# One value product for the last key tile: a padded tile of four keys with its three precision terms on different partitions

### What is the reference?

```python
def _L1_xattn_ref(x, context, Wq, Wkv, Wo, ln_g, ln_b):   # 16 heads of 64
    ctx = _layernorm(context, ln_g, ln_b)
    q = x @ Wq
    k, v = jnp.split(ctx @ Wkv, 2, axis=-1)
    q, k, v = map(split_heads, (q, k, v))
    sim = jnp.einsum('bhid,bhjd->bhij', q, k) * scale
    attn = jax.nn.softmax(sim, axis=-1)
    out = jnp.einsum('bhij,bhjd->bhid', attn, v)
    return merge_heads(out) @ Wo
...
x = x + jnp.tanh(g_xattn[0]) * _L0_xattn_ref(_layernorm(x), ctx_1024, ...)
x = x + jnp.tanh(g_ffn[0]) * _L0_ffn_ref(_layernorm(x), ...)
x = x + jnp.tanh(g_xattn[1]) * _L1_xattn_ref(_layernorm(x), ctx_1024, ...)
x = x + jnp.tanh(g_ffn[1]) * _L1_ffn_ref(_layernorm(x), ...)
```

### Which lines change?

Four rows of the last tile are copied by DMA to partitions 0 to 3, 32 to 35 and 64 to 67 of a zeroed tile, `tail`, which is then transposed in place of the old last tile. In step 40 of the first group VectorE overwrites partitions 32 to 63 of the high part with the low part of the rows. In the last step of each group ScalarE writes the rounded exponentials as float16, VectorE overwrites partitions 64 to 95 with the low part of the exponentials, and one value product takes all three terms. The low parts of these last steps go to VectorE in all groups (before, in one of five); the steps in which GpSimd splits the next weights follow the list of VectorE's steps.

```diff
+        k.tail = k.sb("tail_rows", [P, 2, D], FP16)
+        k.tail_ready = k.sem("tail_ready")
...
+        pool.memset(k.tail[:, :, :], 0.0).then_inc(self.mask_ready, 1)
...
             for g in range(G):
-                lo, hi = GT * g, min(GT * g + GT, UT)
+                lo, hi = GT * g, min(GT * g + GT, FULL)
                 sp.wait_ge(nl_ready, hi)
...
+            sp.wait_ge(nl_ready, UT)
+            sp.wait_ge(opening.mask_ready, 2)
+            turned = 16 * (G - len(opening.HEAD))
+            sp.wait_ge(opening.landed, turned)
+            for part in range(3):
+                sp.dma_start(k.tail[32 * part:32 * part + TAIL, :, :], k.n_rows[P - TAIL:P, FULL, :, :]).then_inc(opening.landed, 16)
+            sp.wait_ge(opening.landed, turned + 16 * 3)
+            sp.dma_start_transpose(k.n_t[:, FULL, :, :], k.tail[:, :, :].rearrange("p a d -> p (a d)")).then_inc(k.n_turned, 16)
             sp.wait_ge(joins.sum_ps, 1)
...
+    TAIL_STEP = 40
+    TERM = {"rows lo": slice(32, 64), "exps lo": slice(64, 96)}
+
+    def tail_exps(u, w):
+        return eh[:, u % R, 0:w].bitcast(FP16)
+
+    def tail_low(eng, u, w):
+        at = TERM["exps lo"]
+        low = tail_exps(u, w)[at]
+        return eng.tensor_tensor(low, e[at, u % R, 0:w], low, ALU.subtract)
...
-        return u >= UT and u % DVE_EVERY == DVE_EVERY - 1
+        return u % UT == UT - 1 or u >= UT and u % DVE_EVERY == DVE_EVERY - 1
...
-                        ins = pe.matmul(o[:, at:at + TAIL], q, k.n_t[:, FULL, 0, P - TAIL:P], start=True, stop=True)
+                        ins = pe.matmul(o[:, at:at + TAIL], q, k.n_t[:, FULL, 0, 0:TAIL], start=True, stop=True)
...
+                if j == UT - 1:
+                    pe.wait_ge(k.tail_ready, 1)
+                    pe.wait_ge(high_exp, u + 1)
+                    pe.wait_ge(dve_low, lows_till(u))
+                    pe.matmul(o, k.tail[:, 0, :], tail_exps(u, w), start=False, stop=True).then_inc(pv_done, 1)
+                    return
...
-                pe.matmul(o, k.n_rows[:, j, 0, :], el[:, q, 0:w], start=False, stop=j == UT - 1).then_inc(pv_done, 1)
+                pe.matmul(o, k.n_rows[:, j, 0, :], el[:, q, 0:w], start=False, stop=False).then_inc(pv_done, 1)
...
-            pe.wait_ge(k.n_turned, 16 * G)
+            pe.wait_ge(k.n_turned, 16 * (G + 1))
...
-                act.activation(eh[:, u % R, 0:w], ps[:, u % NSB, 0:w], ACT.Exp).then_inc(high_exp, 1)
+                act.activation(tail_exps(u, w) if j == UT - 1 else eh[:, u % R, 0:w], ps[:, u % NSB, 0:w], ACT.Exp).then_inc(high_exp, 1)
...
-                    dve.tensor_tensor(el[:, q, 0:w], e[:, q, 0:w], eh[:, q, 0:w], ALU.subtract).then_inc(dve_low, 1)
+                    if u % UT == UT - 1:
+                        tail_low(dve, u, w).then_inc(dve_low, 1)
+                    else:
+                        dve.tensor_tensor(el[:, q, 0:w], e[:, q, 0:w], eh[:, q, 0:w], ALU.subtract).then_inc(dve_low, 1)
...
+                if u == TAIL_STEP:
+                    at = TERM["rows lo"]
+                    dve.wait_ge(k.n_turned, 16 * (G + 1))
+                    dve.tensor_copy(k.tail[at, 0, :], k.tail[at, 1, :]).then_inc(k.tail_ready, 1)
```

More of the change, by code:

```diff
@@ L1336, in __init__ @@
         self.inner, self.h, self.ht = (k.sb(f"f0_{n}", [P, 2, 512], FP32, scope) for n in ("inner", "h", "h_t"))
-        self.up_ready, self.in_ready, self.h_ready, self.turned, self.ht_ready, self.down_done, self.cw_ready = (
-            k.sem(f"f0_{n}") for n in ("up", "in", "h", "turned", "ht", "down", "cw"))
+        self.up_ready, self.in_ready, self.h_ready, self.turned, self.ht_ready, self.down_done = (
+            k.sem(f"f0_{n}") for n in ("up", "in", "h", "turned", "ht", "down"))
     def cols(self, g):
```

### What does the profiler show before the change?

The page is one execution under the profiler, slowest core; times in us unless marked ns, Lnnn a source line. Parts: engine busy times, 40 slices in busy tenths (PEclk is TensorE's granted clock), DMA queues, the critical chain, the costliest instruction groups (busy, mean ns, idle before and its releaser), DMA issues. The chain is left out here.

```text
span 801.6 us, 17080 instructions; the slowest of 8 cores (800.8 to 801.6 us)
## 1 busy us (share of the span) xinstructions
PE 782.9 (98%) x6066; PEld 474.0 (59%) x6066; DVE 535.3 (67%) x1159; ACT 601.1 (75%) x1287; POOL 522.4 (65%) x610
## 2 busy tenths in 40 slices
PE   8999999998999999999999899999999999999998
PEld 3677677755777777545555676555444444444448
DVE  6998877667777777599984596874665466521124
ACT  4788787666888886699995677678667766788863
POOL 3987877625888887268860076556667767788830
DMA  8611112200111224210000000330000000000000
GB/s 202 145 28 27 29 28 21 32 1 2 27 28 28 21 22 136 65 42 1 2 1 0 1 2 23 137 124 36 0 2 1 1 1 0 1 1 1 1 1 5
DMA packets 36084, 24.56 MB, mean 31 GB/s; under 512 B 25888, under 2 KB 34848, under 8 KB 35104
## 3 DMA queue, kind: packets, MB, share of 16 engines
q1 hardware_dynamic: 36000, 23.48, 12.6%
HBM read 17.25 MB, written 0.07 MB: 22 GB/s over the span
## 5 line engine op out<-in xcount | busy, mean ns | idle before, releaser
L1863 POOL TENSOR_TENSOR x_exps_lo<-x_exps,x_exps_hi 128x512 f16<-128x512 f32 (+2 forms) x204 | 188.0, 929 | 126.9 <-ACT x_exps L1846 100.7
L1139 POOL TENSOR_TENSOR slot_exps_lo<-slot_exps 128x1024 f16<-128x1024 f32 (+1 forms) x102 | 189.0, 1853 | 59.6 <-ACT slot_exps L1047 59.3
L1172 DVE TENSOR_REDUCE slot_mx<-ps 128x1 f32<-128x1024 f32 x153 | 186.6, 1219 | 14.4 <-PE ps L872 12.9
L1845 ACT ACTIVATE x_exps_hi<-ps 128x512 bf16<-128x512 f32 (+2 forms) x255 | 131.0, 514 | 77.6 <-PE ps L1774 74.2
L1047 ACT ACTIVATE slot_exps<-ps,slot_nb 128x1024 f32<-128x1024 f32 x153 | 168.7, 1103 | 4.9 <-DVE slot_nb L1175 3.6
L1894 DVE TENSOR_REDUCE run_max<-ps 128x1 f32<-128x512 f32 (+1 forms) x208 | 130.1, 665 | 44.7 <-PE ps L1746 43.1
L1846 ACT ACTIVATE x_exps<-ps 128x512 f32<-128x512 f32 (+2 forms) x255 | 129.7, 509 | 0.0
L870 PE MATMUL ps<-slot_qh,ctx_rms_t 128*128 128x512 f16 x302 | 114.5, 379 | 2.8 <-ACT slot_exps L1047 2.5
L871 PE MATMUL ps<-slot_ql,ctx_rms_t 128*128 128x512 f16 x302 | 114.5, 379 | 0.0
L872 PE MATMUL ps<-slot_qh,ctx_rms_t 128*128 128x512 f16 x302 | 114.5, 379 | 0.0
L1053 ACT ACTIVATE slot_vh<-ctx_rows,slot_rec 128x129 f16<-128x129 f32 x153 | 61.2, 400 | 55.5 <-DVE slot_rec L1183 54.6
(11 more groups left out here) (274 smaller groups left out, 1293.8 us busy)
## 6 DMA issues: line engine op xcount, KB each, us to landing
ffn_w<-in_ffn_w SPq DMA_DIRECT2D x4, 1536.0 KB, 8.2
ffn_w<-in_ffn_w SPq DMA_DIRECT2D x1, 2176.0 KB, 11.6
ffn_w<-in_ffn_w SPq DMA_DIRECT2D x1, 2048.0 KB, 9.1
ctx_rows<-in_ctx SPq DMA_DIRECT2D x2, 512.0 KB, 7.9
ctx_rows<-in_ctx SPq DMA_DIRECT2D x1, 1024.0 KB, 9.6
ctx_rows<-in_ctx SPq DMA_DIRECT2D x1, 896.0 KB, 10.8
ffn_w<-in_wv_t SPq DMA_DIRECT2D x1, 512.0 KB, 7.6
ffn_w<-in_wo SPq DMA_DIRECT2D x1, 512.0 KB, 9.3
```

The lines of the kernel that those rows point to most:

```text
L1139: pool.tensor_tensor(el[:, q, at], e[:, q, at], top(e[:, q, at]), ALU.subtract).then_inc(el_ready, 1)
L1172: m_chain(dve.tensor_reduce(mx[:, q, :], ps[:, b:b + 2, :], AX.XY, ALU.max))
L1845: act.activation(eh[:, u % R, 0:w], ps[:, u % NSB, 0:w], ACT.Exp).then_inc(high_exp, 1)
L1863: pool.tensor_tensor(el[:, q, 0:w], e[:, q, 0:w], eh[:, q, 0:w], ALU.subtract).then_inc(pool_low, 1)
```

### How fast was the old version?

| what | value |
|---|---|
| time, median of 3 runs | 804.47 us (803.74 to 804.71) |
| the profiled execution's own time | 803.47 us |
| its span on the slowest core | 801.6 us |
| TensorE products, busy | 782.9 us (98%) |
| ScalarE | 601.1 us (75%) |
| VectorE | 535.3 us (67%) |
| GpSimd | 522.4 us (65%) |
| granted TensorE clock, all cores | 1.00 |
| one value product of the low part (line 1786), 255 of them | 85.8 us, 337 ns mean |

### Did it help?

Run time stayed within half a per cent, down by 0.28%.

The changed kernel took 802.12 us against 804.40 us, a ratio of 0.9972 with an interval of 0.9960 to 0.9983: faster by 2.3 us, and by 1.4 us at the least by that interval. In the repeat of the change, in the kernel before beside it and in the run with eight added waits, some cores ran at a lower granted clock (0.996, and 0.964 on two cores of the run with waits), so of the repeat the ratio counts, and of the run with waits only the end of the span.

A forecast was written before the change was run, and what follows sets the result against it. The prediction took TensorE, without idle time at full clock, to set the pace where the change acts. Its terms, 0.32 + 2 x 0.42 + 0.5 = 1.66 us saved, led to 802.8 us, within 802.2 to 804.0.

The forecast's parts named there:

- The price of a product: Value products of each head group's last step: 0.212 us per 512 columns, two removed, 0.42 us per 512-column group.
- The first group: Last step of the 128-column head group: paced by VectorE's maxima, so removing two products counted as nothing.
- The last group: End of the last head group: VectorE, not GpSimd, makes the low part, so the product starts about 0.5 us sooner.
- The steps as a whole: All head groups' last steps together: 0.32 + 2 x 0.42 + 0.5 = 1.66 us saved.
- The price of the preparation: Copies and transpose ahead of the first feed-forward's weights on the DMA queue: no cost, some 80 us of slack.
- The step that failed: Whole kernel: the 1.66 us saved in the steps carried over to the time, giving 802.8 us.
- The feared side: Last steps: single product waits for its low part, four times 1 us, giving 806.8 us; slower by over 0.2%: chance 0.04.

The follow-up runs named there:

- second measurement: The changed kernel run again unaltered, beside new runs of the kernel before: 803.54 us against 806.23 us, ratio 0.9978 (0.9966 to 0.9990).

### Why the direction was right and the size was not

**The main cause.** The kernel is faster because TensorE, which sets the pace of the cross attention, makes ten products less, two in the last step of each of five head groups. With that step cut to one product in the kernel before (the two low terms left out), and nothing else changed, it took 802.44 us against 803.96 us, a ratio of 0.9981 (0.9972 to 0.9990); with two products of zeros put back into the changed kernel it took 803.73 us, a ratio of 0.9996 (0.9987 to 1.0005) to before. Moving the low parts of the last steps to VectorE alone gave 803.75 us, the preparation of the tile alone 804.32 us.

**The price of a product was right.** The forecast took 0.212 us for one product of 512 columns, and so, for the two that go, 0.32 us in the group of 384 columns and 0.42 us in each of two groups of 512. Each group has 51 steps, and the scores run three steps ahead of the values. On core 5, from the third score product of step 104 to that of step 155, which holds the end of the group of 384 columns, the time fell from 77.77 to 77.45 us, by 0.32; from there to step 206 by 0.47; from there to step 254 by 0.44. Only four keys were ever in this tile, and each of its products cost as much as one of 128 keys. The tail product, with twelve rows that are not zero, is followed after 0.22 us like a full one. The Trainium skill, "TensorE: Matmul & The Clock Gate", section "Why this matters for your kernels", states that a single product over 32 rows takes as long as one over 128. No run here has a product over fewer than 128 rows; what the trace shows is that rows of zeros save no time.

**The first group was counted as nothing, and gave 0.12 us.** The forecast put its first group, 128 columns wide, at nothing, because VectorE's search for the next group's key maxima paces it. It does, with VectorE busy for all of the 5 us from 475 to 480 us, but only up to step 36; the last step of the group is step 50, and there TensorE has no idle time. Third score products of steps 53 and 104, the kernel before and then after:

```profile
489.96 0.33 PE L1774 MATMUL ps<-q_shifted_hi,ctx_ln_t 128*128 128x384 f16 x1
...
551.14 0.38 PE L1774 MATMUL ps<-q_shifted_hi,ctx_ln_t 128*128 128x512 f16 x1
```

```profile
489.87 0.33 PE L1795 MATMUL ps<-q_shifted_hi,ctx_ln_t 128*128 128x384 f16 x1
...
550.93 0.38 PE L1795 MATMUL ps<-q_shifted_hi,ctx_ln_t 128*128 128x512 f16 x1
```

The distance is 61.18 us before and 61.06 after. The two removed products of the first group stand between these points.

**The last group was read rightly, and was 0.08 us smaller.** The forecast gave it 0.5 us: GpSimd's queue of low parts holds back the last product, and VectorE would free it sooner. From the last score product to the last value product it took 2.84 us before and 2.42 after, 0.42 less. The forecast let the product start at the moment the low part ends; it started 0.15 us later. Neither part of the change does all of it alone. With the product count alone the single product waited 0.61 us for GpSimd and came 2.94 us after the last score; with the low part moved alone the last product came 2.59 us after it. So the last group is the one place where the parts of the change need each other.

**The steps as a whole** gave 1.77 us (312.94 to 311.17) where 1.66 was forecast.

**The price of the preparation was missed.** The forecast let the three copies and the transpose that fill the new tile fall into slack, at no cost, and so they did where it looked: the second load of the weights still landed at 343.5 us for a first use at 427. But from the store of the output to the end of the span it became 0.36 us longer, 2.33 instead of 1.97 us, on every core. With the preparation alone it was 2.32 us, with eight idle waits alone in SyncE's program 2.20 us. The store lands 1.6 us after its issue in all of these kernels, so the growth stands behind its landing. How SyncE's longer program delays the end was not settled.

**The step that failed is the last one, from the microseconds saved to the time.** The forecast took its 1.66 us from 804.47 us as if the time were a span, and got 802.8 us; 802.12 us was measured. Two things were wrong in this step, and they may overlap.

First, the part of the time that no trace shows is not constant. By the traces a core gains 1.77 - 0.36 = 1.4 us, and averaged over all cores the span fell from 801.1 to 799.7 us. The time fell by 2.28 us in the first measurement and by about 1.8 us in the second, so by these spans 0.9 and 0.4 us of the gain lie outside the span. The time less the span of the slowest core is 1.70 us on the mean for the changed kernel, and 1.71 in the second measurement; for the kernel before it is 2.24 beside the runs with one part each and 1.98 beside the second measurement, with 1.69 to 3.28 in single executions. With one product alone it is 1.92, with two products put back 1.90, with the low parts moved 2.31, with the preparation 2.28. Why was not tried, and stays open; as the kernel before alone moves from 2.24 to 1.98, no part of the change is shown to cause it. It does account for the time with one product alone, which fell by 1.5 us with a stretch only 1.2 us shorter.

Second, the starting point was high. The kernel before read 804.47 us in the three executions that the forecast starts from and 804.40 in the first measurement, but 803.96 us beside the later runs. From 803.96 us the same 1.66 us lead to 802.3 us. So of the 0.7 us between forecast and measurement 0.5 us is the starting value, and the lower bound of 802.2 us, 0.6 us under the forecast, left too little room. Why the kernel before read higher at first is not known: the spans of those executions are not on record, except one of 801.6 us in an execution that took 803.47 us.

The sum of 1.66 us is near the second measurement's 1.8 us partly by luck: the end's missed 0.36 us and the part outside the span have opposite signs.

**The feared side did not come.** The forecast's way to a slower kernel was that the single product waits for its low part at once, a microsecond in each of four groups. In the third group the low part was there 1.24 us early, even though GpSimd's work had stretched it; only the last group waits, 0.26 us.

### What carries over to other kernels?

Where TensorE has no idle time, a product over a nearly empty tile costs what a full one costs, so terms that share an accumulator can be stacked on unused partitions and made one product; multiply the products saved by the measured distance between products, group by group. Look at the pace at the very step where the products go, not at the group's mean: a group paced by another engine may be TensorE's again by its last step. Gains near a thousandth of the time need a range that allows for what lies outside the span, here 0.3 to 0.5 us on the mean, and a starting value from more than three executions, as the kernel before alone moved by 0.4 us between measurements.

### What did the runs show that was not expected?

The low part over 32 partitions, in the changed kernel's last step, takes as long as that over 128 in the kernel before: 0.68 us against 0.69 us for 512 columns. It saved VectorE nothing.

Beside GpSimd's split of the weights the same operations of VectorE stretched, to 1.27 us over 32 partitions at 626.08 us in the changed kernel, and to 1.00 us over 128 in the step before. The Trainium skill, "SBUF — State Buffer", section "Who interferes with whom", says that an operation of VectorE with both inputs in SBUF contends with one of GpSimd that reads SBUF; these rows agree. Yet not every operation beside a split stretched: at 563.84 us VectorE started 0.08 us ahead of a split, ran beside it for 0.60 us, and took its 0.68 us as when alone; before the 1.27 us at 626.08 us it was the split that had started, 0.75 us earlier.

Eight waits that wait for nothing in SyncE's program lengthened the end of the span by 0.23 us, although they stand ahead of the loads of the first feed-forward's weights, the second of which is issued at 334.6 us in the kernel before.
